# A new order of work on four engines and new PSUM banks in a gated cross-attention and feed-forward block

## What was changed

The order of work changes on all four compute engines, and each stage gets other PSUM banks: every batch now has its own entry in the lists for projections, turned attention and `attend`, and most waits for a freed bank go. Helpers that did both halves of a batch now do one half `t` a call (`exps`, `attend`, `add_attention`, `shift_residual`, `norm2` and `normalise`, which no longer takes the reciprocal itself); `stats1` is split from `moments1`, and `ffn1` into `ffn1_gate` and `ffn1_up`. Parts of batches 2 and 3 (`moments2`, the last half of `add_attention(3)`, the turns of `x2`) stand among the feed-forward steps. After step 13 the matmuls with `w_linear` skip two steps and then run five behind instead of three, and `aq` has 8 buffers instead of 5. No arithmetic is added or left out. In the diff the bodies that only lose their loop over `t` are cut.

```diff
-    NAQ = 5
+    NAQ = 8
     LAG = 3
+    HOLD = 14
+    HELD = 2
...
-        q_b = [bank[0], bank[1]]
-        k_b = [bank[7], bank[5]]
-        enrg = bank[2:6]
-        turn_b = [bank[6], bank[1]]
-        pv_b = [bank[7], bank[0]]
-        gate_b = bank[2:4]
-        up_b = bank[4:6]
-        y_b = [bank[0:2], bank[6:8]]
-
-        x2_b = [bank[6], bank[1], bank[6], bank[7]]
+        q_b = [bank[7], bank[6], bank[3], bank[1]]
+        k_b = [bank[5], bank[4], bank[3], bank[2]]
+        enrg = [bank[5], bank[4], bank[6], bank[0]]
+        turn_b = [bank[7], bank[1], bank[0], bank[3]]
+        pv_b = [bank[5], bank[7], bank[2], bank[0]]
+        x2_b = [bank[5], bank[3], bank[5], bank[0]]
+        gate_b = [bank[3], bank[7]]
+        up_b = [bank[6], bank[4]]
+        y_b = [[bank[1], bank[2]], [bank[5], bank[0]]]
...
-            def normalise(b):
+            def normalise(b, t):
                 pool.wait_ge(rsum_ready, b + 1)
-                for t in range(LT):
-                    nc.gpsimd.tensor_scalar(attn[:, b, t], e[:, b, t], rsum[:, b, t:t + 1], 1.0, ALU.mult,
-                                            ALU.mult).then_inc(pool_attn_ready, 1)
-
-            def shift_residual(b):
-
+                nc.gpsimd.tensor_scalar(attn[:, b, t], e[:, b, t], rsum[:, b, t:t + 1], 1.0, ALU.mult,
+                                        ALU.mult).then_inc(pool_attn_ready, 1)
+
+            def shift_residual(b, t):
                 pool.wait_ge(nms1_ready, b + 1)
-                pool.wait_ge(x2_ready, LT * (b + 1))
-                for t in range(LT):
-                    nc.gpsimd.tensor_scalar(res[:, b, t], x2[:, b, t], 1.0, nms1[:, b, t:t + 1], ALU.mult,
-                                            ALU.add).then_inc(res_ready, 1)
+                pool.wait_ge(x2_ready, LT * b + t + 1)
+                nc.gpsimd.tensor_scalar(res[:, b, t], x2[:, b, t], 1.0, nms1[:, b, t:t + 1], ALU.mult,
+                                        ALU.add).then_inc(res_ready, 1)
...
-            rstd1(0)
             load_w_gating(2)
             load_w_linear(0)
-            rstd1(1)
             load_w_gating(3)
             load_w_linear(1)
-            normalise(2)
-            normalise(3)
-            rstd1(2)
+            rstd1(0)
+            rstd1(1)
+            normalise(2, 0)
+            normalise(2, 1)
+            shift_residual(0, 0)
+            normalise(3, 0)
+            normalise(3, 1)
             rstd2(0)
             rstd2(1)
+            rstd1(2)
             rstd1(3)
-            shift_residual(0)
+            shift_residual(0, 1)
+            shift_residual(1, 0)
+            shift_residual(1, 1)
             rstd2(2)
-            shift_residual(1)
+            shift_residual(2, 0)
             rstd2(3)
-            shift_residual(2)
-            shift_residual(3)
+            shift_residual(2, 1)
+            shift_residual(3, 0)
+            shift_residual(3, 1)
...
+            exps(0, 0)
+            exps(0, 1)
             k_out(2)
-            exps(0)
             q_out(3)
+            exps(1, 0)
             k_out(3)
+            exps(1, 1)
             attn_out(0)
-            exps(1)
-            exps(2)
+            exps(2, 0)
+            exps(2, 1)
             attn_out(1)
-            exps(3)
+            exps(3, 0)
+            exps(3, 1)
             attn_out(2)
             nc.scalar.activation(table[:, :], tg[:, 0:1], ACT.Gelu_apprx_tanh)
@@ -382,17 +388,16 @@
             xq_out(1)
             for s in range(S):
                 gelu(s)
-                if s == X_AFTER[0] - 2:
+                if s == 3:
                     norm2(2)
-                if s == X_AFTER[1] - 2:
+                if s == 5:
+                    xq_out(2)
                     norm2(3)
-                if s == X_AFTER[0]:
-                    xq_out(2)
-                if s == X_AFTER[1]:
+                if s == 6:
                     xq_out(3)
+                if s == HT + LAG - 1:
+                    scale_out(0)
                 if s == HT + LAG:
-                    scale_out(0)
...
                 for t in range(LT):
                     nc.vector.bn_stats(st1[:, b, t], x_sb[:, b, t]).then_inc(st1_ready, 1)
+
+            def moments1(b):
                 for t in range(LT):
                     dve.wait_ge(st1_ready, LT * b + t + 1)
                     nc.vector.bn_aggr(mv1[:, b, t], st1[:, b, t]).then_inc(mv1_ready, 1)
@@ -421,7 +428,7 @@
...
             k_out(0)
+            stats1(0)
             k_out(1)
-            stats1(0)
             row_max(0)
             stats1(1)
-            normalise(0)
             row_max(1)
+            invert_sum(0)
+            normalise(0, 0)
+            moments1(0)
+            normalise(0, 1)
+            stats1(2)
+            row_max(2)
+            invert_sum(1)
             scales1(0)
-            row_max(2)
-            normalise(1)
+            normalise(1, 0)
+            normalise(1, 1)
+            moments1(1)
             row_max(3)
+            invert_sum(2)
+            stats1(3)
             scales1(1)
-            invert_sum(2)
-            stats1(2)
+            add_attention(0, 0)
+            add_attention(0, 1)
+            stats2(0, 0)
             invert_sum(3)
-            add_attention(0)
-            stats2(0, 0)
             stats2(0, 1)
             moments2(0)
-            add_attention(1)
+            add_attention(1, 0)
+            add_attention(1, 1)
             stats2(1, 0)
             stats2(1, 1)
             moments2(1)
-            norm2(0)
-            stats1(3)
-            norm2(1)
+            norm2(0, 0)
+            norm2(0, 1)
+            moments1(2)
+            norm2(1, 0)
+            norm2(1, 1)
+            moments1(3)
             scales1(2)
-            add_attention(2)
+            add_attention(2, 0)
+            add_attention(2, 1)
             scales1(3)
-            add_attention(3)
             stats2(2, 0)
+            add_attention(3, 0)
             stats2(2, 1)
-            moments2(2)
             dve.wait_ge(yscale_ready, 1)
             for s in range(S):
                 if s == S - 1:
                     round_product(s - 1)
                 product(s)
+                if s == 0:
+                    stats2(3, 0)
+                if s == 3:
+                    stats2(3, 1)
                 if 1 <= s < S - 1:
                     round_product(s - 1)
                 if s == 1:
-                    stats2(B - 1, 0)
-                    stats2(B - 1, 1)
+                    moments2(2)
                 if s == 2:
-                    moments2(B - 1)
+                    add_attention(3, 1)
+                if s == 3:
+                    moments2(3)
...
             def project_q(b):
                 pe.wait_ge(s_ctx[min(b, len(CTX_CUTS) - 1)], 16)
-                if b >= 2:
-                    pe.wait_ge(q_ready, b - 1)
-                nc.tensor.matmul(q_b[b % 2][:, 0:L], wqT, cT[:, b * L:(b + 1) * L], start=True,
+                nc.tensor.matmul(q_b[b][:, 0:L], wqT, cT[:, b * L:(b + 1) * L], start=True,
                                  stop=True).then_inc(q_done, 1)
             def project_k(b):
-                if b >= 2:
-                    pe.wait_ge(dve_k_ready, b - 1)
-                nc.tensor.matmul(k_b[b % 2][:, 0:L], wkT, cT[:, b * L:(b + 1) * L], start=True,
+                pe.wait_ge(s_ctx[min(b, len(CTX_CUTS) - 1)], 16)
+                if b == 2:
+                    pe.wait_ge(q_ready, 3)
+                nc.tensor.matmul(k_b[b][:, 0:L], wkT, cT[:, b * L:(b + 1) * L], start=True,
                                  stop=True).then_inc(k_done, 1)
             def energy(b):
@@ -596,27 +615,17 @@
                     pe.wait_ge(attn_ready, LT * (b + 1))
                 else:
                     pe.wait_ge(pool_attn_ready, LT * (b - 1))
-                if b >= 2:
-
-                    pe.wait_ge(attnT_ready, b - 1)
-                if b == 1:
-
-                    pe.wait_ge(q_ready, B)
-                turn(turn_b[b % 2], attn[:, b]).then_inc(attn_turned, 1)
-
-            def attend(b, parts=tuple(pairs(range(LT), range(KC)))):
+                if b == 2:
+                    pe.wait_ge(exp_ready, LT * B)
+                turn(turn_b[b], attn[:, b]).then_inc(attn_turned, 1)
+
+            def attend(b, t):
                 pe.wait_ge(attnT_ready, b + 1)
                 pe.wait_ge(s_xT[b], 16)
-                if b == 0:
-                    pe.wait_ge(act_k_ready, 1)
-                if b == 1:
-                    pe.wait_ge(q_ready, 3)
-                if b >= 2:
-                    pe.wait_ge(x2_ready, LT * (b - 1))
-                for t, k in parts:
-                    mm = nc.tensor.matmul(halves(pv_b[b % 2])[:, t], xT_sb[:, b, k, t * P:(t + 1) * P],
+                for k in range(KC):
+                    mm = nc.tensor.matmul(halves(pv_b[b])[:, t], xT_sb[:, b, k, t * P:(t + 1) * P],
```

(120 more changed lines are left out.)

## The program it belongs to

```python
# x: (4, 256, 256) f32, ctx_1024: (4, 256, 128), Wq, Wk: (128, 128)
# w_gating: (2, 256, 1024), w_linear: (1024, 256)
def attention(teacher_logits, teacher_features, Wq, bq, Wk, bk):
    query = jnp.einsum('bnc,dc->bnd', teacher_features, Wq) + bq
    key = jnp.einsum('bnc,dc->bnd', teacher_features, Wk) + bk
    energy = jnp.einsum('bnd,bmd->bnm', query, key)
    attention = jax.nn.softmax(energy, axis=-1)
    return jnp.einsum('bln,bmn->blm', teacher_logits, attention)

def ffn(x, w_gating, w_linear):        # _qdot: both operands cast to fp8 (e4m3), bf16 out
    gate_value = jax.nn.gelu(_qdot(x, w_gating[0]))
    activations = gate_value * _qdot(x, w_gating[1])
    return _qdot(activations, w_linear)

x = x + jnp.tanh(g_xattn[0]) * attention(_layernorm(x), ctx_1024, Wq, bq, Wk, bk)
x = x + jnp.tanh(g_ffn[0]) * ffn(_layernorm(x), w_gating, w_linear)
```

## Where the time went without the edit

| | before |
|---|---|
| median of 3 runs | 52.33 us (52.1 to 52.38) |
| the profiled execution | 52.47 us, with a span of 50.6 us |
| PE busy | 42.7 us (84%) |
| DVE busy | 37.7 us (75%) |
| ACT busy | 27.1 us (54%) |
| POOL busy | 19.8 us (39%) |
| chain that ended last | PE 48%, DVE 26%, ACT 8%, DMA 5%, issue 4% |
| mean granted TensorE clock | 0.991 |

### Its profile

One profiled execution on the slowest core, in us unless ns is written; L12 is line 12 of the kernel. 1 busy time (PEld: TensorE's weight loads), 2 busy tenths in 40 slices (PEclk: granted clock), 3 DMA queues, 4 the chain that ended last, 5 costly groups with the idle time before them and its releaser, 6 DMA issues.

```text
span 50.6 us, 859 instructions
## 1 busy us (share of the span) xinstructions
PE 42.7 (84%) x245; PEld 28.9 (57%) x245; DVE 37.7 (75%) x123; ACT 27.1 (54%) x61; POOL 19.8 (39%) x40
## 2 busy tenths in 40 slices
PE   0999999999496999974959999999999999996300
PEld 0327788877166888842414556656555869882000
DVE  2101399994897989999999699298777899789920
ACT  4512408929866991045628965984444955554000
POOL 3100186993045960576058049800000399005000
PEclk9999999999999999999999999999999999999996
DMA  0587999999999950000000000000000005420083
GB/s 0 122 271 238 342 323 289 392 237 123 106 105 104 105 47 6 0 0 0 0 0 0 13 0 0 0 0 0 0 0 0 6 23 191 136 78 0 0 298 117
DMA packets 3460, 4.64 MB, mean 92 GB/s; under 512 B 384, under 2 KB 2048, under 8 KB 3456
## 3 DMA queue, kind: packets, MB, share of 16 engines
q1 hardware_dynamic: 2592, 3.80, 22.5%
q0 software_dynamic: 864, 0.79, 16.7%
HBM read 5.90 MB, written 1.05 MB: 137 GB/s over the span
## 4 chain that ended last, share of the span: by engine, by line
PE 48%; DVE 26%; ACT 8%; DMA 5%; issue 4%; POOL 2%; DVEq 1%; ACTq 0%
PE bank L682 11%; PE bank L657 9%; PE bank L663 8%; DMA par<-params_ctxT 5%; PE bank L581 5%; DVE x L447 5%; PE bank L564 5%; PE bank L570 4%; DVE ap L476 4%; PE bank L617 3%; DVE aq L485 3%; DVE st L452 3%; DVE xh L466 3%; ACT gl L354 2%; PE bank L588 2%
## 5 line engine op out<-in xcount | busy, mean ns | idle before, releaser
L476 DVE SCALAR_TENSOR_TENSOR ap<-bank,gl 128x512 f16<-128x512 f32 (+1 forms) x20 | 11.6, 582 | 3.6 <-PE bank L663 2.7
L354 ACT ACTIVATE gl<-bank 128x512 bf16<-128x512 f32 (+1 forms) x20 | 10.0, 508 | 6.0 <-PE bank L657 6.0
L663 PE MATMUL bank<-xq,wg 128*128 128x512 fp8e4 (+1 forms) x40 | 10.2, 337 | 0.7 <-DVE ap L476 0.6
L657 PE MATMUL bank<-xq,wg 128*128 128x512 fp8e4 (+1 forms) x40 | 10.2, 337 | 0.7 <-ACT xq L345 0.7
L682 PE MATMUL bank<-wl,aq 128*128 128x256 fp8e4 x64 | 10.1, 273 | 0.7 <-DVE aq L485 0.6
L682 PEld LDWEIGHTS bank<-wl,aq 128*128 128x128 f16 x64 | 6.0, 98 | 4.1 <-DVE aq L485 1.6
L617 PE MATMUL bank<-attnT,xT_sb 128*128 128x256 f32 x32 | 7.6, 382 | 0.0
L485 DVE TENSOR_SCALAR aq<-ap 128x512 uint16<-128x512 uint16 (+1 forms) x20 | 6.9, 350 | 0.0
L617 PEld LDWEIGHTS bank<-attnT,xT_sb 128*128 128x128 f32 x32 | 5.8, 190 | 0.8 <-ACT attnT L334 0.2
L663 PEld LDWEIGHTS bank<-xq,wg 128*128 128x128 fp8e4 x40 | 3.7, 98 | 4.3 <-DVE ap L476 2.2
L279 POOL TENSOR_TENSOR yo<-ys,res 128x256 f32<-128x256 f32 x4 | 2.9, 746 | 7.3 <-ACT ys L362 7.3
(11 more groups left out here) (50 smaller groups left out, 57.8 us busy)
## 6 DMA issues: line engine op xcount, KB each, us to landing
x_sb<-x SPq DMA_DIRECT2D x4, 256.0 KB, 5.2
xT_sb<-xT SPq DMA_DIRECT2D x4, 256.0 KB, 5.7
out<-yo SPq DMA_DIRECT2D x6, 128.0 KB, 2.0
wg<-w_gating POOLq DMA_DIRECT2D x4, 128.0 KB, 7.1
par<-params_ctxT SPq DMA_DIRECT2D x1, 258.0 KB, 2.8
par<-params_ctxT SPq DMA_DIRECT2D x1, 256.0 KB, 4.5
wl<-w_linear POOLq DMA_DIRECT2D x2, 128.0 KB, 7.7
out<-yo SPq DMA_DIRECT2D x1, 256.0 KB, 2.0
```

The source lines that it names most:

```text
L354: nc.scalar.activation(gl[:, s % 2, toks], gate_b[s % 2][:, toks], ACT.Gelu_apprx_tanh).then_inc(gelu_ready, 1)
L476: nc.vector.scalar_tensor_tensor(ap[:, s % NAP, toks], up_b[s % 2][:, toks], ACT_SCALE, gl[:, s % 2, toks], ALU.mult, ALU.mult).then_inc(p ...
L657: mm = nc.tensor.matmul(gate_b[s % 2][:, toks], wg8[:, c, k, 0, o:o + P], xq[:, g, k, toks], start=(k == 0), stop=(k == KC - 1))
L663: mm = nc.tensor.matmul(up_b[s % 2][:, toks], wg8[:, c, k, 1, o:o + P], xq[:, g, k, toks], start=(k == 0), stop=(k == KC - 1))
```

## Forecast, written ahead of the run

TensorE was taken to set the pace from 3.5 us to its last matmul, so only its waits could go: 2.0 + 0.3 + 0.4 = 2.7 us off 52.33 us gives 49.6 us, range 48.7 to 51.3 us.

## Timing with the edit

New time over old: 0.9358, so faster.

The kernel after takes 49.15 us (median of 4 runs, 48.92 to 49.66) against 52.36 us (52.1 to 53.33): the ratio is 0.9358, with a 95% interval of 0.930 to 0.942. Ratios here leave disturbed runs out and medians do not, so the two can differ by almost one per cent.

A forecast was written before the change was run, and what follows sets the result against it.

The forecast's parts named there:

- The four waits ahead of the feed-forward steps: TensorE before the feed-forward steps: new lists win back nearly all of 2.07 us of waits, counted as 2.0 us.
- The first feed-forward steps: VectorE's work on batches 2 and 3 moves between the products, its load staying close to full: 0.3 us of gain.
- The held steps: End of kernel: two held steps give TensorE other matmuls during its 0.64 us wait, last up matmuls run earlier: 0.4 us.
- the sum of 2.7 us: Whole kernel: 2.0 + 0.3 + 0.4 us of gain, taking 52.33 us to 49.6 us.
- the first term: The 2.0 us expected from taking out TensorE's four waits before the feed-forward steps.
- The way to a slower kernel: In-order lists of GpSimd and ScalarE cross more; waits over a microsecond each, without VectorE slack, give 52.9 us; slower: 0.06.

## Afterwards

### Why the prediction was right, and where its sum was off

The main cause is that TensorE waits less; it does the same work. From the first energy matmul to the end of the last matmul it needed 47.37 - 6.19 = 41.18 us before and 43.50 - 6.19 = 37.31 us after (a profile of the new kernel with the same early start), 3.87 us less for the same matmuls. The tail behind the last matmul grew from 3.23 to 3.50 us, which leaves the 3.6 us by which the span fell, from 50.6 to 47.0 us. By the timed runs the gain is 3.2 to 3.5 us (52.36 to 49.15 us, and 52.86 to 49.40 us on another chip). TensorE's time falls into three stretches: to the first gate matmul, on to the gate matmuls of feed-forward step 8, and on to its last matmul. Each row has its bounds, its length, TensorE's busy time in it (and the matmuls), the granted clock as a share of the upper level, and two columns on DMA; the kernel before first, then the new one:

```profile
6.19:23.53 17.34, 15.26 (x82) 1.00 0.75 137
23.53:34.20 10.67, 10.00 (x60) 1.00 0.01 2
34.20:47.37 13.17, 12.44 (x94) 1.00 0.12 42
```

```profile
6.19:21.52 15.33, 15.00 (x81) 1.00 0.85 155
21.52:31.18 9.66, 9.66 (x62) 1.00 0.00 0
31.18:43.50 12.32, 12.20 (x94) 1.00 0.13 45
```

Idle time fell from 3.48 to 0.45 us, by 3.03 us, and busy time by 0.84 us.

- **The four waits ahead of the feed-forward steps, forecast at 2.0 us: right in kind, and right in size in part by luck.** The prediction named four waits (0.64 and 0.45 us for softmax rows, 0.29 us for `xh`, 0.69 us for `xq`) and expected the new lists to take nearly all of them out, with the first gate matmul near 21.5 us. They went, the gate matmul came at 21.52 us in the profile with the early start, and the stretch fell from 17.34 to 15.33 us. But counted from start to start, as shown below, the four had cost 0.81, 0.62, 0.46 and 0.87 us, so 2.76 us and not 2.07 us; a new wait for GpSimd's rows took 0.49 us of it back, and small gaps some 0.26 us. Two of the four were tested: with ScalarE's first list put back in the new kernel, TensorE waited 1.01 and 0.76 us for softmax rows and the time rose from 49.40 to 51.34 us; with both turns of x2 put behind the attends, it waited 0.95 us ahead of the first gate matmul, and the stretch was 1.3 us longer. These two do not add up to the gain, since the first also upsets the match with TensorE's new order. What took out the waits of 0.45 and 0.29 us was not tried alone.
- **The PSUM banks alone gain nothing, in line with a sum that had no term for them.** The old order on the new banks was 1.6% slower than the kernel before (0.4% to 2.8%), with the old waits for softmax rows, `xq` and the first product in place and a new one of 0.56 us where the key of batch 2 shares a bank with its query. So the gain needs the new order of work; the new order on the old banks was not run.
- **The first feed-forward steps, forecast at 0.3 us: the step that failed.** I argued that moving VectorE's work between the products only moves it, as VectorE stays nearly full. The stretch from step 0 to step 8 fell from 10.67 to 9.66 us, so by 1.0 us: before, the up matmuls of step 2 came 0.72 us late by the starts, and those of step 4 another 0.27 us. Putting that work of VectorE back alone brought a 0.73 us wait of TensorE at step 2 and made the stretch 0.87 us longer. What counts is when TensorE first needs a product. Work put ahead of it delays the engine that has no slack; between later products it fits in, as each step leaves VectorE time over (a product 0.6 us and a rounding 0.2 us, against 0.87 us of gate and up matmuls and, from step 3 on, 0.43 us with `w_linear`).
- **The held steps (matmuls with `w_linear` run two steps later at the end), forecast at 0.4 us: right that TensorE's wait goes, not seen in the time.** They shortened TensorE's last stretch by 0.62 us, from 12.94 to 12.32 us. But 0.34 us went back behind the last matmul, mostly because the last three output transfers now queue at their issue. Without held steps the kernel took 49.35 us, within the noise of the 49.15 and 49.40 us with them. The wait itself was in the main a long rounding: 0.70 us beside an addition of GpSimd, 0.23 us with held steps, where it ended before that addition.
- **Something that the prediction left out shortened the last stretch by another 0.23 us (13.17 to 12.94 us even without held steps).** Before, one rounding of VectorE took 0.84 us (a like one takes 0.28 us) from 40.03 us on, just behind the start of GpSimd's output additions at 39.99 us, and the matmuls with `w_linear` that need it started 0.43 instead of 0.22 us behind the up matmuls. In the new kernel ScalarE's `scale_out`, which releases these additions, comes a step earlier; no rounding there takes over 0.48 us, and that gap is gone. The move of `scale_out` was not tried alone.
- **So the sum of 2.7 us was too small by 0.9 us of span:** the first term fits, the first feed-forward steps gave 0.7 us more than their 0.3 us, the last stretch 0.45 us more than its 0.4 us, and the tail took 0.27 us back, which no term held.
- **The way to a slower kernel did not come about.** The prediction feared that GpSimd's detour through the residual and ScalarE's early `norm2(3)` would cost more than a microsecond each. The first cost TensorE 0.25 to 0.33 us of idle time ahead of the fourth turn of softmax rows, and the second, ahead of the gelu of step 6, delayed no gate matmul by more than 0.1 us.

Why the idle column is too low a price shows in TensorE's rows at the wait for the second batch's softmax rows, first in the kernel before and then in the new one, where nothing is waited for:

```profile
11.93 1.10 PE L617 MATMUL bank<-attnT,xT_sb 128*128 128x256 f32 x4
13.67 0.66 PE L588 MATMUL bank<-ident,attn 128*128 128x128 f32 x4 [0.64 <-DVE attn L440]
```

```profile
12.04 1.10 PE L626 MATMUL bank<-attnT,xT_sb 128*128 128x256 f32 x4
12.97 0.60 PE L607 MATMUL bank<-ident,attn 128*128 128x128 f32 x4
```

The turn started 1.74 us behind the attend group before and 0.93 us behind it after: 0.81 us lost where the row says 0.64 us idle. At the up matmuls of step 2 it was 0.72 against 0.56 us, ahead of the first gate matmul 0.87 against 0.69 us. So a wait cost its idle time and some 0.17 us, in which the last matmul of a broken stream still counts as busy. Five waits fewer (six gone, one new) make 0.85 us, which is the 0.84 us by which the busy time fell. The Trainium skill, page "TensorE: Matmul & The Clock Gate", section "Step-by-step: what each phase is for", says that the drain of a matmul overlaps the next one in a stream and is paid when a matmul stands alone; the traces agree, with a group of two gate matmuls of 0.59 us in the record and the next group 0.43 us after its start.

### What to carry to other kernels

Where one engine sets the pace, price a wait by start to start, as the gap between when the stream would have gone on and when it did, and not by the idle column. Then order every helper engine's list by when the pacing engine needs each result, and put work that it needs late behind the first results that it needs early, even if the helper is as busy as before. Move the lists and the banks together: half of a reordering can lose as much as the whole gains. Here the new banks alone made the kernel 1.6% slower, and the old list of ScalarE in the new order gave back all of the gain ahead of the first gate matmul (17.55 us against 17.34 us before and 15.33 us with the new list).

### What the runs showed of the hardware

The same kernel starts its matmuls at two speeds for a time that varies from run to run. Pairs of 256-column projections started 0.85 us apart at first and 0.43 us apart later; the first energy matmul came at 6.19 us in one profile of the kernel after and at 7.01 us in another, and between 6.03 and 7.03 us over the eight profiles of this study. The profiled times of the two are 49.03 and 49.66 us, so most of the 0.82 us shows in the time. The granted clock of the stretch from 3.4 to 7.4 us is shown as 1.00, the upper level, in the profiles of before and after alike, so it doesn't show this. The Trainium skill, page "TensorE: Matmul & The Clock Gate", section "What's actually happening", tells of a start at the lower of the two clock levels whose count of slow matmuls is "run-variable". The doubled spacing and its spread agree with that, the granted clock in the profile does not, so what slows the start isn't shown here.

VectorE's rounding of a product took 0.28 us for 512 columns and 0.22 us for 256 wherever it ran undisturbed. In all eight profiles every one that took 0.40 us or more ran beside an operation of GpSimd on a 128x256 tile, and the longest, 0.84 and 0.70 us, began 0.04 to 0.11 us after the start of one. Other roundings beside GpSimd kept their 0.28 to 0.30 us, so the overlap alone does not make one long, and no run tried it alone.
